# Expert rows scattered back to token order tile by tile, with slot and destination numbers carried in each row

## The diff under test

- Rows grow from 128 to 132 numbers (ROW). Behind the 128 channels stand, for both copies of a token, its slot number (plus 8192 times the layer's number, so that rows left by the first layer are told from those of the second) and the number of its place in token order in `scr_o` (`ids`: behind the 2944 slots, 1024 places for each copy). Two DVE copies at the end of `ranks` write them into XN.
- After each `slot_load`, a new DVE step `dest` finds each slot row's destination: which of its two slot numbers is this slot's own (`mine`), and the place number that goes with it; a slot that holds no row gets its own slot as destination.
- `slot_load` loads a group of four tiles at a time, six loads instead of three.
- `rows_out` and `gather` are gone. After each tile POOL scatters its 128 result rows to their places (`back`, one indirect DMA). When all 23 have landed, SP loads each copy's 1024 rows with one plain DMA (`rows_in`), and DVE combines as before.
- h is no longer kept: POOL makes 1 + rstd and mean * rstd in two more operations, and DVE writes x + h over x in one pass (`with_h`). The POOL add `residual` goes (in the expert layers).
- A constant moves into another tensor's space, two constants (`ids`, `mine`) are loaded more, and LEADS and URGENT have other numbers (19 of 36 leads, 16 of 41 urgencies, and one new), so the order is another one.

```
-SLOT_TILES, GROUP = 23, 4
+SLOT_TILES, GROUP, ROW = 23, 4, 132
...
-            h, ready, xn, r2 = normed_twice(("x", b), state["x"])
-            s = add("residual", [("pool", 2350, "residual")], dict(h=ready, x=state["x"], xn=r2), b=b, h=h)
+            s = add("stats", [("dve", 2300, "stats")], dict(src=state["x"]), b=b, src=("x", b))
+            r = add("rstd", [("pool", 3000, "rstd")], dict(v=[s["stats"]]), b=b, of="all")
+            s = add("norm", [("dve", 2130, "norm")], dict(v=[r["rstd"]]), dict(dst=XN), b=b, src=("x", b), ring="XN", at=8)
+            x = add("with_h", [("dve", 2130, "with_h")], dict(v=[r["rstd"]], n=normed), b=b)
...
-                if t % 8 == 0:
-                    load = add("slot_load", [("sp", ISSUE, "")], dict(y=placed), dict(pt=PT), leaves=dict(PT=2), b=b, k=t // 8, ...)
                 if t % GROUP == 0:
+                    load = add("slot_load", [("sp", ISSUE, "")], dict(y=placed), dict(pt=PT), leaves=dict(PT=2), b=b, t=t, n=n, ...)
...
+                    to = add("dest", [("dve", 900, "dest")], dict(y=[load["dma"]]), pt=load.use["pt"], b=b, t=t, n=n, stage=stage)
+                    load.use["pt"].give(s["slot_turn_mm"], to["dest"])
...
+                back = add("back", [("pool", 1115, "")], dict(rows=[down["rows"]], to=[to["dest"]]), b=b, t=t, yt=group["yt"], ...)
+                group["back"].append(back["dma"])
                 if t % GROUP == n - 1:
-                    s = add("rows_out", [("sp", ISSUE, "")], dict(rows=group["rows"]), b=b, yt=group["yt"], t0=t + 1 - n, n=n, ...)
-                    group["yt"].give(s["dma"])
+                    group["yt"].give(*group["back"])
+                    returned += group["back"]
...
             for c in range(2):
-                for i in range(0, NT, 2):
-                    s = add("gather", [("pool", 2230, "")], dict(rows=rows_out, slots=slots), ...)
+                got = add("rows_in", [("sp", ISSUE, "")], dict(rows=returned), dict(pt=PT), b=b, c=c, ...)
...
+            def with_h(s):
+                for i in range(NT):
+                    a = v.tensor_scalar(X[:, b, i, :], X[:, b, i, :], RS[b][:, 16 + i:17 + i], RS[b][:, 24 + i:25 + i], ALU.mult, ALU.subtract)
+            def dest(s):
+                rows = PT[s["pt"].i][:, 0:ROW * n].rearrange("p (n c) -> p n c", c=ROW)
+                mine = C["mine"][:, :, t:t + n]
+                last(v.tensor_tensor(HIT[:, 0:n, :], rows[:, :, 128:130], mine[:, s["stage"] + 1, :].unsqueeze(2).broadcast_to([128, n, 2]), ALU.is_equal))
+                settled()
+                last(v.tensor_tensor(HIT[:, 0:n, :], HIT[:, 0:n, :], rows[:, :, 130:132], ALU.mult))
+                settled()
+                last(v.tensor_tensor(HIGH[:, 0:n], HIT[:, 0:n, 0], HIT[:, 0:n, 1], ALU.max))
+                settled()
+                v.tensor_tensor(TO[b][:, t:t + n], HIGH[:, 0:n], mine[:, 0, :], ALU.max).then_inc(S["dest"], 1)
...
+                v.tensor_copy(XN[:, :, 130:132], C["ids"][:, :, :])
+                v.tensor_scalar(XN[:, :, 128:130].rearrange("p n c -> p c n"), SF[:, :, :], 8192.0 * (s["stage"] + 1), None, ALU.add)
...
-            def gather(s):
-                for i in (s["i"], s["i"] + 1):
-                    p.indirect_dma_start(PT[s["pt"].i][:, 128 * i:128 * i + 128], None, scr_o[b],
-                                         bass.IndirectOffsetOnAxis(ap=SL[b][:, c, i:i + 1], axis=0)).then_inc(S[s.signals["dma"].name], 16)
+            def back(s):
+                w.wait_all(s.needs["rows"])
+                w.wait_all(s.needs["to"])
+                p.indirect_dma_start(scr_o[b], bass.IndirectOffsetOnAxis(ap=TO[b][:, t:t + 1], axis=0), SG[s["yt"].i][:, at:at + 128], None).then_inc(
+                    S[s.signals["dma"].name], 16)
```

More of the change, by code:

```diff
@@ L732, in sink_prologue, with experts @@
             return va, v_ready
-        def experts():
-            h, ready, xn, r2 = normed_twice(("x", b), state["x"])
-            xt, t, read = transposed(("XN", xn), 0, 128, XT, 0, r2, scale=("rmsw", 0))
-            s = add("residual", [("pool", 2350, "residual")], dict(h=ready, x=state["x"], xn=r2), b=b, h=h)
-            xa = [s["residual"]]
-            h.give(s["residual"])
+        def experts(stage):
+            s = add("stats", [("dve", 2300, "stats")], dict(src=state["x"]), b=b, src=("x", b))
+            r = add("rstd", [("pool", 3000, "rstd")], dict(v=[s["stats"]]), b=b, of="all")
+            s = add("norm", [("dve", 2130, "norm")], dict(v=[r["rstd"]]), dict(dst=XN), b=b, src=("x", b), ring="XN", at=8)
+            xn, normed = s.use["dst"], [s["norm"]]
+            x = add("with_h", [("dve", 2130, "with_h")], dict(v=[r["rstd"]], n=normed), b=b)
+            xt, t, read = transposed(("XN", xn), 0, 128, XT, 0, normed, scale=("rmsw", 0))
             s = add("route", [("pe", 1850, "route_mm"), ("dve", 3070, "route_gap route_top")], dict(src=t), dict(bank=RA, ga=GA), xt=xt)
@@ L765, in experts @@
                     s.use["bank"].give(s["slot_turn"])
[L766 to L769, removed]
+                    group = dict(yt=s.use["yt"], ready=[s["slot_turn"]], up=[], back=[], rg=None)
+                    to = add("dest", [("dve", 900, "dest")], dict(y=[load["dma"]]), pt=load.use["pt"], b=b, t=t, n=n, stage=stage)
+                    load.use["pt"].give(s["slot_turn_mm"], to["dest"])
                 wl = add("weights", [("sp", 2 * ISSUE, "")], dict(slots=slots), dict(wb=WB), leaves=dict(WB=int(t % GROUP == 0)), t=t, b=b,
@@ L878, in program @@
         SS = [sb("SS%d" % i, [128, 8]) for i in range(NB)]
-        POWER, RS = sb("POWER", [128, 16]), [sb("RS%d" % i, [128, 16]) for i in range(NB)]
+        POWER, RS = sb("POWER", [128, 16]), [sb("RS%d" % i, [128, 32]) for i in range(NB)]
         SQK = sb("SQK", [128, 160])
@@ L884, in program @@
         SL = [sb("SL%d" % i, [128, 2, 8], U32) for i in range(NB)]
+        TO = [sb("TO%d" % i, [128, SLOT_TILES], U32) for i in range(NB)]
+        HIT, HIGH = sb("HIT", [128, GROUP, 2]), sb("HIGH", [128, GROUP])
         EO = [sb("EO%d" % i, [1, 24], I32) for i in range(NB)]
@@ L1717, in residual @@
                 p.tensor_tensor(X[:, b, :, :], X[:, b, :, :], HB[s["h"].i][:, :, :], ALU.add).then_inc(S["residual"], 1)
-            work = dict(rstd=rstd, biased=biased, split_hi=split_hi, split_lo=split_lo, ones=ones_, padding=padding, turn_mul=turn_mul, scatter=scatter, gather=gather,
+            work = dict(rstd=rstd, biased=biased, split_hi=split_hi, split_lo=split_lo, ones=ones_, padding=padding, turn_mul=turn_mul, scatter=scatter, back=back,
                         residual=residual)
```

97 lines of the change are left out of this document (51 added, 46 removed).

## The program it belongs to

```
y = rmsnorm(h); logits = y @ gate.T; vals, idx = top_k(logits, 2); w = softmax(vals)
h_e = silu(y @ W1[e].T) * (y @ W2[e].T);  out_e = h_e @ W3[e].T         # 8 experts, 352 hidden units
x = x + h + sum over the token's two experts of w * out_e
```

## Where the time went without the edit

| | us |
|---|---|
| median of 3 runs | 2767.42 (2761.36 to 2775.89) |
| profiled execution | 2760.11 |
| its span, first to last instruction | 2758.3 |
| mean granted PE clock | 0.918 |
| DVE busy | 1628.1 (59%) |
| ACT busy | 1443.7 (52%) |

### One profiled run, no edit

How to read it: one execution, slowest core, us unless ns; L and a number is a source line. 1 busy time by engine, 2 the same in 40 slices (tenths; PEclk the granted TensorE clock), 3 DMA queues, 4 the chain that set the end, 5 groups by cost and what they waited for, 6 DMA issues and landing times.

```text
span 2758.3 us, 49767 instructions
## 1 busy us (share of the span) xinstructions
PE 2298.4 (83%) x19922; PEld 1234.8 (45%) x19922; DVE 1628.1 (59%) x3443; ACT 1443.7 (52%) x2121; POOL 623.3 (23%) x533
## 2 busy tenths in 40 slices
PE   5488898898899999998999899868886878948883
PEld 2011231232222335444435575535784756736873
DVE  7988878888885314326615644754473836634442
ACT  1067767767788887764586354322333334413331
POOL 2400000020010203223212412342115241243224
PEclk7599999999999999998999999988987889978996
DMA  4600101011010112012112342143534352514663
GB/s 149 205 14 21 40 14 47 23 45 35 23 48 20 46 35 72 25 44 89 48 54 51 118 142 86 35 130 104 152 114 140 95 172 60 160 47 153 190 185 100
DMA packets 162221, 229.56 MB, mean 83 GB/s; under 512 B 19264, under 2 KB 86336, under 8 KB 161736
## 3 DMA queue, kind: packets, MB, share of 16 engines
q1 hardware_dynamic: 148776, 205.91, 25.3%
q0 software_dynamic: 8192, 16.79, 2.0%
q10 hardware_dynamic: 5024, 3.67, 0.4%
HBM read 151.90 MB, written 74.95 MB: 82 GB/s over the span
## 4 chain that ended last, share of the span: by engine, by line
PE 55%; DVE 21%; issue 6%; ACT 5%; another core or an unknown queue 4%; DMA 4%; POOL 3%; SPq 2%; ACTq 0%; POOLq 0%; DVEq 0%
PE PS L1120 12%; DVE MS L1505 12%; PE PS L1169 8%; PE PS L1103 7%; PE PS L1074 7%; PE PS L1085 5%; PE PS L1186 4%; ACT PT L1276 4%; PE PS L965 2%; PE PS L1004 2%; PE PS L994 2%; PE PS L1130 2%; DVE XN L1372 1%; SPq L1738 1%
## 5 line engine op out<-in xcount | busy, mean ns | idle before, releaser
L1276 ACT ACTIVATE PT<-PS 128x1024 f32<-128x1024 f32 (+5 forms) x1216 | 1028.5, 905 | 535.2 <-PE PS L1103 472.6
L1505 DVE TENSOR_REDUCE MS<-PS 128x2 f32<-128x1024 f32 (+3 forms) x736 | 785.9, 1100 | 336.8 <-PE PS L1085 211.1
L1120 PE MATMUL PS<-PT,VA 128*9 128x512 f32 (+10 forms) x6720 | 570.4, 439 | 17.0 <-issue 9.2
L1103 PE MATMUL PS<-QO,KO 51*128 51x512 bf16 (+13 forms) x3360 | 437.8, 305 | 47.1 <-DVE MS L1505 21.5
L1074 PE MATMUL PS<-c_half 128*128 128x128 bf16 (+4 forms) x1472 | 326.8, 305 | 107.1 <-DVE MS L1505 65.0
L1085 PE MATMUL PS<-KO,QO 48*128 48x512 bf16 (+3 forms) x1984 | 304.6, 332 | 106.5 <-DVE MS L1505 79.6
L1169 PE MATMUL PS<-SG,WB 128*128 128x128 f32 x2208 | 297.5, 288 | 20.8 <-issue 8.7
L1085 PEld LDWEIGHTS PS<-KO,QO 48*128 48x128 bf16 (+1 forms) x1984 | 112.9, 98 | 430.4 <-DVE MS L1505 226.7
L1103 PEld LDWEIGHTS PS<-QO,KO 51*128 51x128 bf16 (+4 forms) x3360 | 150.7, 95 | 317.0 <-issue 121.9
L1169 PEld LDWEIGHTS PS<-SG,WB 128*128 128x128 f32 x2208 | 277.8, 202 | 28.9 <-issue 27.3
L1298 ACT ACTIVATE HM<-PS 128x384 f32<-128x384 f32 x184 | 90.4, 491 | 259.6 <-PE PS L1169 231.1
(11 more groups left out here) (155 smaller groups left out, 2265.7 us busy)
## 6 DMA issues: line engine op xcount, KB each, us to landing
WB<-in_mW SPq DMA_DIRECT2D x184, 384.0 KB
scr_o<-SG SPq DMA_DIRECT2D x40, 256.0 KB
PT<-scr_y SPq DMA_DIRECT2D x16, 512.0 KB, 5.3
KO<-scr_k_full SPq DMA_DIRECT2D x32, 204.0 KB
QO<-scr_q_full SPq DMA_DIRECT2D x32, 192.0 KB
scr_q_causal<-PQ SPq DMA_DIRECT2D x24, 256.0 KB
QO<-scr_q_causal SPq DMA_DIRECT2D x32, 192.0 KB
scr_q_local<-PQ SPq DMA_DIRECT2D x24, 256.0 KB
```

The lines of the kernel that those rows point to most:

```text
L1103: p = mm(pb[0:kn, h2, at:at + tn], k[:, k0:k0 + kn], q[:, t0:t0 + tn], start=not masked, stop=True, skip_group_check=masked)
L1120: p = mm(bank[32 * h:32 * h + D + 1, c0:c0 + tn], va[0:kn, :], pt[0:kn, h % 2, at:at + tn], start=s["first"] and j == 0, stop=s["last"] an ...
L1276: e = activation(pt[0:r, :, a:b], ps[0:r, :, a:b], ACT.Exp, scale=s["A"].scale)
L1505: v.tensor_reduce(to, got, AX.X, ALU.max).then_inc(S["top"], 1)
```

## Timing with the edit

New time over old: 0.9736, so faster.

| | before | after |
|---|---|---|
| median, us | 2767.46 (2761.36 to 2775.89, 4 runs) | 2691.68 (2689.06 to 2695.85, 4 runs) |
| profiled execution / its span, us | 2760.11 / 2758.3 | 2689.31 / 2687.5 |
| mean granted PE clock | 0.918 | 0.930 |

The ratio is 0.9736 (95% interval 0.9718 to 0.9754): 2.6% faster. The forecast was 2699, the range 2662 to 2772.

A forecast was written before the change was run, and what follows sets the result against it. PE's time was taken to bound the kernel, held up by bursts of indirect DMAs at 1.25 us. Terms 35 + 15 + 14 + 14 - 9 - 1 = 68 off 2760 gave 2692, or 2699 on the median's level; range 2662 to 2772.

The forecast's parts named there:

- A: Five gather bursts beside ordinary PE work: removing them gives back 35 us of PE idle time, bounds 0 and 46.
- D: From the last expert row to the span's end: 16.2 us instead of 30.0, gain 14, bounds 10 and 17.
- E: Destination-finding operations added on DVE: 40 us in all plus 3 for copies, 9 of it costing time.
- G: Remaining changes (second norm, SP loads, longer rows) at nothing; new order may give or take 15, taken as 0.
- B: Long hole where 32 indirect DMAs run in a row, 2423 to 2460: gain 15 us, bounds 0 and 20.
- C: Last expert tiles, after 2707: back at the old rate without the gathers, gain 14 us, bounds 0 and 16.
- F: POOL's residual adds go, small norm operations come: cost 1 us; new waits in POOL's queue 0, bounds 0 and 15.
- rival 4: Single scatters wait behind POOL's other work and go out in clumps of five and more: 2748 us, chance 0.08.
- 1, half way: Burst holes go, but the fixed order meets other waits; half of A to C: 2731 us, chance 0.20.
- 2, dependencies: PE's holes are dependencies, not the bursts' doing, so only D is left: 2763 us, chance 0.12.
- 3, a price for each indirect DMA whatever its pitch: Each indirect DMA costs 0.58 us of PE, a pitch of 2.0 us being too close: 2805 us, chance 0.12.

The follow-up runs named there:

- e7: Kernel before with each indirect gather replaced by a plain DMA of 128 consecutive rows, row order left out: 2635.5 us, ratio 0.9534.
- e1: Changed kernel planned with the leads and urgent set of the kernel before: 2672.8 us, ratio 0.9666.
- e9: Kernel before with a one-column pow behind each gather DMA (pitch about 1.8 us) in seven of eight gather stages: 2713.0 us, ratio 0.9829.
- e3: Kernel before with an idle GpSimd operation behind each gather DMA (pitch 2.6 us), except batch 3's last layer: 2812.4 us, ratio 1.0165.
- e4: Changed kernel with an idle GpSimd operation behind row scatters (pitch 2.6 us), except the last batch's last layer: 2730.9 us, ratio 0.9867.
- e5: Changed kernel in the old order, with fillers behind row scatters differing by stage (none, memset, pows of 1 to 3 columns): 2650.5 us, ratio 0.9598.
- e10: Changed kernel in the old order, with a one-column pow behind each row scatter in all eight stages (pitch about 1.83 us): 2655.4 us, ratio 0.9621.
- e12: Changed kernel in the old order, row scatters of three stages at 1.83 us, late row loads and combines moved behind last weights and gating: 2640.4 us, ratio 0.9548.

## Review

### Why the prediction was right, and where only by luck

The time was forecast within 7 us, but by a sum whose two sides were both too small; that they made up for each other is luck. From the runs, against a kernel before at 2764: taking the indirect gathers away is worth 129 (e7 keeps plain ones), what else the change does costs 37 on balance (e1 against e7), the new order 19 (changed kernel against e1). 129 - 37 - 19 = 73, which is the measured ratio by construction and no check of it. Forecast: A to D 78, E to G 10. The 129 are not A to D to the letter, since e7 keeps row stores and a gather stage at its end: 19.6 us from the last store to the end of its span, where the changed kernel has 14.5.

**A, B, C, the holes: right mechanism, sized too low.** The reading of the earlier trace rows holds: e9 and e7. A term I left out is the clock: I noted 0.50 to 0.87 in the holes but priced only idle time, and e7 gave back 28 us of busy time beside 94 of idle. In the changed kernel this term came to nothing: PE is busy as long as before. The discount to three quarters for other engines' waits went the same way. What I called "PE held up" is two things, the freeze and the wait for the burst's last rows, which a tile-by-tile scatter shortens together.

**C and D, the end.** Tiles run on to the end: PE 57.84 of 60 us. From the last rows to the end 14.5 us against 16.2 forecast. Not foreseen: the last weights behind row loads in SP's list, for which PE stands idle for 8.0 us.

**E, the destinations.** The four operations were priced by the earlier trace rows at 40 us in all, and a second set made DVE 30 busier; 9 on the path was the forecast, 12 the doubling's price. That DVE as a whole would be 40 us busier was wrong: it is 23.6, the four lines' own busy time being 31 (7.6 + 8.0 + 7.8 + 7.8), with some 8 less elsewhere. With the old order (e1) it is 35.2, so the order moves this figure as well.

**F and the rest of the additions: too low.** If the doubling's 12 is the first set's price too, 37 - 12 leaves some 25 us for the 184 scatters, the row loads and the waits in POOL's and SP's lists, where I put 1. How it splits was not tried. A mild form of rival 4 is in it: in the changed kernel no more than three single scatters go out in a row, but three behind a burst of row scatters, from 1952.7 on, prolong its freeze. A window of after:

```profile
1951.00:1961.00 10.00, 4.56 (x31) 1.75 (x31) 1.16 (x1) 0.66 (x2) 3.93 (x5) 0.50 0.14 45
```

**G, the order.** Taken as 0 with bounds of 15 either way; it took 19.

**Rivals.** 1, half way, came true in no total, though what it named (other waits) is what e3 and e4 ran into. 2, dependencies, is refuted as a whole by the minimum at 1.8 us (69, 27, 92) and is right for the late end of a burst. The Trainium skill's rule in "SBUF — State Buffer", section "Who interferes with whom", that DMA never contends with a compute engine, does not hold for these bursts as a rule for the time: PE was busy 32.83 of 66 us beside indirect gathers and 63.51 beside plain ones. Whether the SBUF's ports, of which that rule speaks, have a part in the freeze no run shows. 3, a price for each indirect DMA whatever its pitch, is refuted by 26 of them beside a full PE, and by e9. 4, clumps of five and more, did not come in the changed kernel; it came in e5, e10 and e12.

### What to carry to other kernels

Read a burst of indirect DMAs in two ways: what all engines do while it lasts (waits with no releaser in the profile, a sagging clock), and who waits for its last row. Spread it over work that is there anyway, or keep its DMAs some 1.8 us apart where other work covers its later end, and look at what then piles up behind it on the same list. Spacing to 2.6 us lost more than the freeze (e3, e4). When a change comes with a new order, measure the two apart: here the code was worth 92 us and the order cost 19.

### What was not expected of the hardware

- Bursts of indirect DMAs from GpSimd at a pitch of 1.25 to 1.32 us stop PE, ACT and DVE from issuing instructions that have nothing to wait for: matmuls that wait for nothing 1.4 us apart, single gaps of up to 9.1 us on PE. At 1.78 us and more this is gone (2.9 us of such waits in e9's gather bursts, against 34.5 before). The pitch within bursts was only varied together with the filler that made it, but the single scatters have none: PE was busy 57.84 of 60 us beside them at 2.3 us and 1.87 of 9 at 1.26. Which shared resource it is stays open.
- Plain DMAs from GpSimd at a pitch of 0.53 us, of the same 64 KB each, do not do it.
